# A graph attention kernel whose last two units get an order of their own

**Profile.** One profiled execution on the slowest core, in us unless ns is written; L12 is line 12 of the kernel. 1 busy time (PEld: TensorE's weight loads), 2 busy tenths in 40 slices (PEclk: granted clock), 3 DMA queues, 4 the chain that ended last, 5 costly groups with the idle time before them and its releaser, 6 DMA issues.

```text
span 1920.0 us, 51026 instructions
## 1 busy us (share of the span) xinstructions
PE 1865.8 (97%) x15766; PEld 1081.1 (56%) x15766; DVE 1475.5 (77%) x5312; ACT 1526.2 (79%) x4553; POOL 1183.8 (62%) x1800
## 2 busy tenths in 40 slices
PE   4899999999999999999999999999999999999996
PEld 1455555555555555555555555555555555555554
DVE  5687777777777777778778778777777777777765
ACT  3688888888888888888888888888878888888874
POOL 3576666666666666666666666666666666666642
PEclk8899999999999999999999999999999999999998
DMA  6466666666666666666666666666666666665654
GB/s 187 132 183 187 198 189 192 195 195 200 196 191 193 194 196 203 203 185 194 193 201 202 199 188 193 195 199 196 190 190 190 195 200 200 196 181 180 184 157 157
DMA packets 445171, 364.68 MB, mean 190 GB/s; under 512 B 212450, under 2 KB 412132, under 8 KB 444900
## 3 DMA queue, kind: packets, MB, share of 16 engines
q1 hardware_dynamic: 444900, 361.43, 62.9%
HBM read 185.09 MB, written 176.16 MB: 188 GB/s over the span
## 4 chain that ended last, share of the span: by engine, by line
PE 91%; DMA 3%; SPq 2%; DVE 2%; ACT 1%; issue 1%; POOL 0%; DVEq 0%; ACTq 0%; POOLq 0%
PE ps_qk L489 13%; PE ps_shared L489 12%; PE ps_shared L491 12%; PE ps_shared L490 12%; PE ps_qk L491 12%; PE ps_qk L490 12%; PE ps_shared L546 9%; PE ps_scores L566 7%; DMA p_moved<-p_dram 1%; SPq L327 1%; ACT probs L664 1%; DMA h_dram<-h_blocks 1%; SPq L288 1%; DMA wf_raw<-in_L_gnn_Wf 0%; DMA h_moved<-h_dram 0%
## 5 line engine op out<-in xcount | busy, mean ns | idle before, releaser
L664 ACT ACTIVATE probs<-probs,exp_bias,exp_scale 128x128 f32<-128x128 f32 x1536 | 734.8, 483 | 6.2 <-POOL exp_bias L420 6.2
L425 POOL TENSOR_TENSOR probs<-probs,row_rcp 128x768 f32<-128x768 f32 x256 | 376.7, 1471 | 574.2 <-DVE row_rcp L826 574.2
L836 DVE SCALAR_TENSOR_TENSOR qk_lo<-ps_qk,qk_bias,qk_hi 128x512 f16<-128x512 f32 x384 | 286.3, 749 | 139.2 <-ACT qk_hi L648 136.8
L849 DVE CUSTOM_DVE_ANT_0 probs<-ps_scores,mask 128x128 f32<-128x128 f32 x1536 | 345.7, 287 | 1.5 <-issue 1.3
L643 ACT ACTIVATE v<-ps_shared 128x384 f32<-128x384 f32 x256 | 125.7, 491 | 258.9 <-PE ps_shared L491 258.9
L859 DVE SCALAR_TENSOR_TENSOR x_tile<-ps_shared,out_scale,x_tile 128x384 f32<-128x384 f32 x256 | 157.9, 617 | 212.0 <-PE ps_shared L491 211.9
L664 ACT ACTIVATION_READ_ACCUMULATOR probs<-probs,exp_bias,exp_scale 128x1 f32 x1536 | 293.1, 191 | 0.0
L648 ACT ACTIVATE qk_hi<-ps_qk,qk_bias 128x512 f16<-128x512 f32 x384 | 259.5, 676 | 40.1 <-PE ps_qk L491 40.1
L432 POOL TENSOR_TENSOR ht_lo<-h_moved,ht_hi 128x384 f16<-128x384 f32 x256 | 236.5, 924 | 64.9 <-ACT ht_hi L634 64.4
L414 POOL TENSOR_TENSOR x_tile<-x_tile,out_bias 128x384 f32<-128x384 f32 x256 | 256.9, 1004 | 0.0
L489 PE MATMUL ps_shared<-wf_hi,ct_hi 128*128 128x384 f16 x768 | 251.7, 328 | 3.2 <-DVE ct_lo L830 3.2
(11 more groups left out here) (85 smaller groups left out, 3524.4 us busy)
## 6 DMA issues: line engine op xcount, KB each, us to landing
p_dram<-p_blocks SPq DMA_DIRECT2D x256, 384.0 KB, 2.4
p_moved<-p_dram SPq DMA_DIRECT2D x1024, 96.0 KB, 2.5
h_dram<-h_blocks SPq DMA_DIRECT2D x256, 192.0 KB, 2.2
h_moved<-h_dram SPq DMA_DIRECT2D x1024, 48.0 KB, 2.0
x_tile<-in_x SPq DMA_DIRECT2D x128, 192.0 KB, 3.0
out_x<-x_tile SPq DMA_DIRECT2D x128, 192.0 KB, 2.6
adj_u<-in_adj SPq DMA_DIRECT2D x64, 64.0 KB, 2.7
wv_raw<-in_L_gnn_Wv SPq DMA_DIRECT2D x2, 576.0 KB, 5.1
```

Of the source, the lines that this page charges most:

```text
L425: nc.gpsimd.tensor_tensor(probs[i % 2][:, :, :], probs[i % 2][:, :, :], row_rcp[i % 2][:, :].rearrange("p (a o) -> p a o", o=1) .to_broadc ...
L664: ins = nc.scalar.activation(probs[i % 2][:, s, :], probs[i % 2][:, s, :], ACT.Exp, bias=exp_bias[i % 2][:, s:s + 1], scale=exp_scale[laye ...
L836: nc.vector.scalar_tensor_tensor(out=qk_lo[b][:, chunk, :], in0=ps_qk[chunk % QK_BANKS][:, :], scalar=qk_bias[layer_of(t)][:, chunk // KT, ...
L849: ins = nc.vector.tensor_tensor_reduce(probs[i % 2][:, s, :], score_bank(i, s // PAIRS)[:, (s % PAIRS) * P:(s % PAIRS + 1) * P], mask[b][: ...
```

**Starting point.**

| | before |
|---|---|
| median of 3 runs (lowest to highest) | 1925.98 us (1924.12 to 3909.51) |
| the profiled execution's own time | 1922.17 us |
| its span | 1920.0 us |
| mean granted clock | 0.992 |
| TensorE busy | 1865.8 us (97%) |
| ScalarE busy | 1526.2 us (79%) |
| VectorE busy | 1475.5 us (77%) |
| GpSimd busy | 1183.8 us (62%) |
| TensorE in the chain that ended last | 91% |

**Task.**

```python
h = jnp.maximum(_layernorm(x, axis=-1), 0.0)
q = _heads(h @ Wq + bq)                      # 6 heads of 64
k = _heads(h @ Wk + bk)
v = _heads(h @ Wv + bv)
scores = jnp.einsum('bhqd,bhkd->bhqk', q, k) / np.sqrt(HEAD_SIZE)
probs = jax.nn.softmax(scores + jnp.where(graph_mask, 0.0, NEG)[:, None], axis=-1)
ctx = jnp.einsum('bhqk,bhkd->bhqd', probs, v)
x = x + ctx.transpose(0, 2, 1, 3).reshape(...) @ Wf + bf
```

**Modification.** The loop over slots now ends before unit `A = LAST - 2`; for units `A` and `B = LAST - 1` each engine and the queue has a written-out list `last_units()`. In TensorE's list the queries and keys of `B` are projected among the scores of `A`, `B` is scored behind them, and the values of `B` follow among the contexts and outputs of `A`. The values of `B` go through the banks of the queries and keys (`ps_qk`). The four graphs' probabilities of `B` lie in two spare `x_tile` buffers instead of the two `probs` buffers, so each graph has a place of its own. The unused loop-register arguments (`m`, `wait_apart`) are taken out of all helpers; the waits that they produced are the same.

```diff
+    A, B = LAST - 2, LAST - 1
+    SPARE = [(GROUPS - AHEAD - 1 - k) % X_BUFFERS for k in range(2)]
-        for t in range(FIRST, LAST + 2):
-            slot(t, None)
+        for t in range(FIRST, A):
+            slot(t)
+        def probs_of(t, i):
+            if t == B:
+                tile = x_tile[SPARE[i // 2]][:, 2 * (i % 2):2 * (i % 2) + 2, :]
+                return tile.rearrange("p a (s k) -> p (a s) k", k=NODES)
+            return probs[i % 2][:, :, :]
-        def v_bank(i):
-            return ps_shared[1 - i % 2]
+        def v_bank(t, i):
+            return ps_qk[i % 2] if t == B else ps_shared[1 - i % 2]
...
+            # TensorE
+            def last_units():
+                score(A, 0)
+                score(A, 1)
+                for piece in range(0, 2):
+                    project_qk(B, piece)
+                score(A, 2)
+                for piece in range(2, 6):
+                    project_qk(B, piece)
+                apply_probs(A - 1, 0)
+                score(A, 3)
+                apply_probs(A - 1, 1)
+                for piece in range(6, 14):
+                    project_qk(B, piece)
+                output(A - 1, 0)
+                project_qk(B, 14)
+                output(A - 1, 1)
+                project_qk(B, 15)
+                apply_probs(A - 1, 2)
+                for piece in range(16, 18):
+                    project_qk(B, piece)
+                apply_probs(A - 1, 3)
+                output(A - 1, 2)
+                score(B, 0)
+                score(B, 1)
+                output(A - 1, 3)
+                score(B, 2)
+                score(B, 3)
+                apply_probs(A, 0)
+                apply_probs(A, 1)
+                project_v(B, 0)
+                output(A, 0)
+                output(A, 1)
+                apply_probs(A, 2)
+                apply_probs(A, 3)
+                project_v(B, 1)
+                output(A, 2)
+                output(A, 3)
+                apply_probs(B, 0)
+                project_v(B, 2)
+                apply_probs(B, 1)
+                project_v(B, 3)
+                output(B, 0)
+                output(B, 1)
+                apply_probs(B, 2)
+                apply_probs(B, 3)
+                output(B, 2)
+                output(B, 3)
...
+            # the queue on SyncE, from the last blocks of A on
+                bring_probs(A, 2)
+                bring_probs(A, 3)
+                keep_probs(B, 0)
+                store(A, 0)
+                store(A, 1)
+                keep_probs(B, 1)
+                bring_probs(B, 0)
+                bring_probs(B, 1)
+                keep_probs(B, 2)
+                store(A, 2)
+                store(A, 3)
+                keep_probs(B, 3)
+                bring_probs(B, 2)
+                bring_probs(B, 3)
...
+            # ScalarE, from the last cast of the keys of B on
+                qk_hi_out(B, 5)
+                ctx_hi(A - 1, 3)
+                exp(B, 0)
+                ctx_hi(A, 0)
+                ctx_hi(A, 1)
+                exp(B, 1)
+                exp(B, 2)
+                ctx_hi(A, 2)
+                ctx_hi(A, 3)
+                exp(B, 3)
+                v_out(B, 0)
+                v_out(B, 1)
+                ctx_hi(B, 0)
+                v_out(B, 2)
+                ctx_hi(B, 1)
+                v_out(B, 3)
+                ctx_hi(B, 2)
+                ctx_hi(B, 3)
...
             def mask_and_max(t, i):
+                if t < B:
+                    wait(dve, p_blocked, unit_count(t, PER, i - 1))
+                else:
+                    for k in range(2 * (i % 2), 2 * (i % 2) + 2):
+                        dve.wait_ge(stored[k], 16 * (GROUPS - AHEAD - i // 2))
+                    dve.wait_ge(bias_ready, unit_count(t, PER, i - 1))
...
             def project_v(t, i):
+                if t == B:
+                    pe.wait_ge(qk_set, unit_count(B, CHUNKS, CHUNKS))
+                    if i >= 2:
+                        pe.wait_ge(v_set, unit_count(t, PER, i - 1))
```

More of the change, by code:

```diff
@@ L80, in chunks_done, with unit_count, group_count, adj_count @@
         return [p // KT for p in PIECES[i][part] if p % KT == KT - 1]
[L82 to L92, removed]
-    def wait(eng, sem, value):
[L95 to L106, removed]
+    def unit_count(t, each=1, plus=0):
+        return each * unit_no(t) + plus
+    def group_count(t, each=1, plus=0):
+        return each * group_of(t) + plus
+    def adj_count(t):
+        return 16 * (unit_no(t) // 2 + 1)
+    def x_count(group):
+        return 16 * (group // X_BUFFERS + 1)
+    def wait(eng, sem, value):
+        if value > 0:
+            eng.wait_ge(sem, value)
     def graph_at(t, i, steps):
@@ L313, in load_out_bias, with keep_blocks, bring_back @@
                 sp.dma_start(f_bias_raw[:, :], layers[l]["bf"].rearrange("(a n) -> a n", a=1)).then_inc(f_loaded, 16)
-            def keep_blocks(t, i, blocked, blocks, dram, kept, back, m):
-                wait_apart(sp, count, back[i], unit_count(t, m, 16 * QUADS))
-                wait_apart(sp, count, blocked, unit_count(t, m, PER, i + 1))
+            def keep_blocks(t, i, blocked, blocks, dram, kept, back):
+                wait(sp, back[i], unit_count(t, 16 * QUADS))
+                wait(sp, blocked, unit_count(t, PER, i + 1))
                 sp.dma_start(dram[i, :, :, :, :].rearrange("a r b n -> (a r) b n"), blocks[i % 2][:, :, :]
                              ).then_inc(kept[i], 16)
-            def bring_back(t, i, dram, moved, kept, back, taken, m):
-                wait_apart(sp, count, taken, unit_count(t, m, PER, i - 1))
-                wait_apart(sp, count, kept[i], unit_count(t, m, 16, 16))
+            def bring_back(t, i, dram, moved, kept, back, taken):
+                wait(sp, taken, unit_count(t, PER, i - 1))
+                wait(sp, kept[i], unit_count(t, 16, 16))
                 for quad in range(QUADS):
@@ L328, in bring_back, with store, slot @@
                                  dram[i, :, :, quad, :].rearrange("a r n -> r a n")).then_inc(back[i], 16)
[L330 to L335, removed]
+            def store(t, i):
+                graph = group_count(t, PER, i)
+                sp.wait_ge(out_added, unit_count(t, PER, i + 1))
+                sp.dma_start(out[graph:graph + 1, :, :].rearrange("b n d -> n (b d)"),
                              x_of(t)[:, i, :]).then_inc(stored[i], 16)
-            def slot(t, m):
+            def slot(t):
                 for i in range(PER):
@@ L355, in slot, with keep_probs, bring_probs @@
                     if exists(t + 4) and layer_of(t + 4) == 0:
-                        load_x(t + 4, i, m)
+                        load_x(t + 4, i)
                     if exists(pu):
-                        bring_back(pu, pi, p_dram, p_moved, p_kept, p_back, ctx_summed, m)
+                        bring_back(pu, pi, p_dram, p_moved, p_kept, p_back, ctx_summed)
                     if exists(hu):
-                        bring_back(hu, hi, h_dram, h_moved, h_kept, h_back, ht_set, m)
+                        bring_back(hu, hi, h_dram, h_moved, h_kept, h_back, ht_set)
+            def keep_probs(t, i):
+                keep_blocks(t, i, p_blocked, p_blocks, p_dram, p_kept, p_back)
+            def bring_probs(t, i):
+                bring_back(t, i, p_dram, p_moved, p_kept, p_back, ctx_summed)
+            def last_units():
+                keep_probs(A - 1, 2)
+                store(A - 2, 3)
+                keep_probs(A - 1, 3)
+                bring_probs(A - 1, 2)
+                bring_probs(A - 1, 3)
+                keep_probs(A, 0)
+                keep_probs(A, 1)
+                store(A - 1, 0)
+                keep_probs(A, 2)
+                store(A - 1, 1)
+                bring_probs(A, 0)
+                keep_probs(A, 3)
+                bring_probs(A, 1)
+                store(A - 1, 2)
+                store(A - 1, 3)
+                bring_probs(A, 2)
[12 more added lines that the diff above has]
+                bring_probs(B, 3)
+                store(B, 0)
+                store(B, 1)
+                store(B, 2)
+                store(B, 3)
             for i in range(PER):
-                load_x(0, i, None)
+                load_x(0, i)
             load_biases(0)
@@ L392, in _, with norm @@
         def _(pool):
[L393 to L399, removed]
+            def norm(t, i):
+                done = unit_count(t, PER, i + 1)
+                wait(pool, h_ready, unit_count(t, PER, i - 1))
+                wait(pool, mean_found, done)
                 nc.gpsimd.tensor_scalar(var_eps[i % 2][:, :], mean_var[i % 2][:, 1:2], EPS, HS ** -2, ALU.add,
@@ L440, in slot, with last_units @@
                     if exists(nu):
-                        norm(nu, ni, m)
+                        norm(nu, ni)
                     if exists(t + 1):
-                        add_out_bias(t + 1, i, m)
+                        add_out_bias(t + 1, i)
                     if exists(pu):
```

(160 more changed lines are left out.)

260 lines of the change are left out of this document (128 added, 132 removed).

**Estimate beforehand.** TensorE was taken to set the time until late, then the last unit's softmax leaves it waiting. 8.4 us of waits filled plus 2.5 us of clock regained gave 10.9 us off 1925.98 us: 1915 us, range 1909 to 1922 us.

**Effect.** About level: a run takes 0.47% less time than it did.

The changed kernel took 1913.72 us (median of 6 runs, 1911.31 to 1914.86) against 1925.25 us for the kernel before (6 runs): by the medians 11.5 us or 0.6% less. The ratio is 0.9953, 95% interval 0.9942 to 0.9964, which is 0.5% or some 9 us (6.9 to 11.2 us). Run again later beside other kernels on one chip it took 1910.32 us against 1920.76 us, 0.9938 (0.9924 to 0.9953). One of the six runs before took 3909.51 us; the ratio leaves it out.

A forecast was written before the change was run, and what follows sets the result against it.

The forecast's parts named there:

- the step that failed: TensorE, last unit: values, contexts and outputs put off behind its earlier scores would stand where the waits were; 8.4 us gained.
- The clock: TensorE, 1890 to 1900 and 1910 to 1920 us: about 3.5 us lost to the lower clock, 2.5 us expected back.
- named waits: TensorE near the end: 8.2 us for probabilities coming back and 3.2 us for contexts' low parts, 11.4 us together.
- 3 us of them: Waits expected to stay, 3 us: the last pair's contexts, their casts and output, and transfers behind stores in the queue.
- the stalls that the prediction named for a slower kernel: TensorE's formerly gapless part: waits on the keys' casts or a store ahead of a needed transfer, exceeding what is filled later.
- The end: From the last residual at 1917.04 us to the program's end: 3 us, expected to stay.
- the four graphs' values: Last unit's value projections on TensorE, put off behind its scores: four times nine matmuls of 0.32 us, 11.5 us.
- The slower case: The hand-made order stalls TensorE in its gapless part for more than it fills later: 1931 us; over 2% slower, chance 0.02.

**Why the prediction was right in size and partly wrong in its reason.**

The measured outcome is 11.5 us less by the medians (1913.72 against 1925.25 us), some 9 us by the ratio (0.9953), and 10.7 us between the two traces. The prediction was 1915 us, 10.9 us less, range 1909 to 1922 us.

**The main cause.** In the kernel before, the end was set by the softmax and the round trip of the very last graph. Counted from the first score of the unit before the last, where the two traces still agree within 0.04 us, the last exponential of the program ended at 51.7 us before and at 40.6 us after, 11.1 us sooner, and the program ended 17.9 and 18.4 us behind it. That 11.1 us has two parts. The last unit's exponentials start 5.4 us sooner: its first score comes 4.0 us sooner (28.7 to 24.7 us), because its values are no longer projected ahead of it, and the way from that score to the first exponential fell from 4.2 to 2.8 us. And they are packed into 13.1 us instead of 18.9 us, 5.7 us less: in the old lists of VectorE and GpSimd a graph's maxima stood behind the reciprocals and the scaling of the graph before it, and so behind that graph's exponentials.

**How steady the distance to the end is.** In eight profiled executions of six kernels the program ended 17.7 to 19.8 us behind the last exponential in seven, and 21.3 us in one. Its two parts move more. From the last exponential to the last graph's context on TensorE it was 9.5 us before and 11.2 and 10.6 us in two traces of the change; from there to the end 8.4 us before, with that context at the lower clock, and 7.2 us after, at the whole clock. That they nearly cancel is luck.

**That both halves are needed** the two parts alone show. With the values ahead of the last scores again and all else kept, the exponentials stayed packed but came 5.8 us later: 0.9990 and 0.9983 of the kernel before in two series of 12 runs. With the values put off alone in the old slots, the exponentials started early but took 20.4 us: 0.9992 (0.9981 to 1.0002). Some 2.1 us of that are owed to where that kernel casts a graph's values. With the new lists kept but the last unit's probabilities in the two shared tiles again, they took 15.1 us and the ratio was 0.9960 (0.9946 to 0.9974), so the separate tiles are the smaller part of the packing, 1 to 2 of 5.7 us.

**What fills the waits brings nearly nothing, and this is the step that failed.** The prediction said that the values, put off behind the last scores, "then stand where the waits were", and took its sum from the waits so filled. With the last unit's values left out of the changed kernel altogether (its contexts used the values that an earlier unit had left), 36 matmuls less, the time was 1909.45 us beside 1910.32 us with them: 0.9 us, inside the error. TensorE's waits grew from 4.7 to 8.8 us instead, and the last exponential stayed at 40.6 us. What counts is that the values no longer stand ahead of the scores, not that they stand in the gaps. For the packed softmax, 5.7 of the 11.1 us, the prediction had no term. The clock was higher with the filler: without it the part from the last graph's context on took 9.2 us instead of 7.2 us, partly at the lower clock. But that context also started 0.9 to 1.5 us sooner behind the last exponential, and the sum is no change. The Trainium skill (Perfetto Trace Analysis, Optimization Strategies) sets the goal to keep the matmul engine as busy as possible, and where it waits, to optimise the engines that block the critical path. The second is what this case shows, by the 11.1 us of the last exponential. A busier TensorE by itself bought no time at the end of this program: TensorE was busy 47.1 us of the last 59.6 us without the values and 51.1 us of 59.1 us with them, for the same time within the error.

**The waits.** The prediction counted 11.4 us of named waits and let 3 us of them stay, 8.4 us gained. The 3 us had no row behind them, so that this came close is partly luck. Measured, all named waits fell from 12.3 us (the 11.4 us and 0.9 us ahead of scores) to 4.6 us, 7.7 us, and TensorE's idle time by 7.6 us. Of the 4.6 us, 2.3 us stand in the part that had no gap (0.8 us for the keys' low parts, 1.5 us for a context's): the stalls that the prediction named for a slower kernel are there. They are small beside the 10.0 us of waits that went away later, but they stand ahead of the last unit's scores, on the chain that set the end. With the values put back ahead of those scores, the first of them came 1.9 us later than in the kernel before. No run took these stalls away; what that would gain is open.

**The clock.** 2.5 us were expected back of about 3.5 us lost. The same matmuls kept TensorE busy 54.3 us of the rest before and 51.2 us after, so 3.1 us came back, nearly all of it. In the kernel before the last graph's context follows a wait of 3.62 us, and its first matmuls are slow:

```profile
1911.58 1.55 PE L546 MATMUL ps_shared<-p_moved,v 128*64 128x128 f32 x12 [3.62 <-DMA p_moved<-p_dram]
```

The same twelve matmuls take 0.88 us in the changed kernel, behind waits of at most 1.0 us. This term was 0.6 us too small and the waits' term 0.8 us too large, so they nearly cancelled, again by luck.

**The end.** The 3 us from the last residual to the end stayed: 3.0 us before, 3.1 us after.

**The values were sized wrongly on the way.** The prediction gave the four graphs' values 11.5 us, 36 matmuls at 0.32 us. That row was an output at the lower clock. At the whole clock, where the values of the kernel before run, their 384-column matmuls start 0.16 us apart. One graph's nine take 1.46 us, from the first of these rows to the output that follows them, and the four graphs' take 5.8 us:

```profile
1876.02 0.33 PE L489 MATMUL ps_shared<-wv_hi,ht_hi 128*128 128x384 f16 x1
1876.18 0.33 PE L490 MATMUL ps_shared<-wv_lo,ht_hi 128*128 128x384 f16 x1
...
1877.48 0.33 PE L489 MATMUL ps_shared<-wf_hi,ct_hi 128*128 128x384 f16 x1
```

With the values ahead of the last scores the first of these scores came 5.9 us later than in the changed kernel, which agrees. The Trainium skill (TensorE: Matmul & The Clock Gate, Back-to-back issue gap) puts the gap of an isolated matmul at columns over 2.4 plus 2.5 ns, and at columns over 1.2 cold; for 384 columns that is an estimate of 162.5 and 320 ns. The spacings of 0.16 and 0.32 us agree, though these matmuls stand in a row. The sum did not use this term, so the size of the forecast did not suffer.

**The slower case** of 1931 us did not come.

**What to carry to other kernels.**

At the end of a pipelined program the busiest engine need not set the time any more: find a late link of the longest chain (here the last exponential), and count from it to the end. Here that distance stayed within 17.7 to 19.8 us in seven of eight traces, so what moved the link moved the end; look at its parts too, as they can move against each other. Put work which nothing waits for behind the scores that start the last chain, and let the last chain's steps run back to back on every engine; either alone gained 0.1 to 0.2% here (the put-off values inside the error), both together 0.5 to 0.6%. A matmul's duration in a row is only its cost if the row's clock is the one at which it will run.

**What the runs showed of the hardware.**

The write of one graph's probabilities to DRAM, 384 KB, took 2.4 us in the median over the kernel before. For the last graph it took 2.5 us before, 3.96 and 3.08 us in the two traces of the changed kernel, and 3.28 and 5.04 us in the two with the values first. So one and the same kernel differs from trace to trace by 0.9 and 1.8 us. The DMA engines' busy share during the write does not explain it: 0.88 beside 2.5 us, and 0.75 beside 5.04 us, first the kernel before, then the one with the values first:

```profile
1905.24:1907.85 2.61, 1.72 (x18) 1.04 (x16) 0.84 (x2) 0.00 (x0) 0.00 (x0) 1.00 0.88 306
```

```profile
1897.20:1902.24 5.04, 3.91 (x30) 2.33 (x30) 2.16 (x4) 0.49 (x1) 0.00 (x0) 1.00 0.75 238
```

The slower write is part of why the way from the last exponential to the last context grew by 1.1 to 1.7 us in the changed kernel; what slowed it is open, as no run took the neighbouring transfers away. The other surprise is that one kernel's last outputs ran at the whole clock in one execution and in part at the lower one in another, behind waits of 1.88 and 0.58 us for the last two graphs' transfers in the one, 2.31 and 1.60 us in the other.
